# A graph layer on one core: a different share of column tiles, halved copies, small list loads, clearing by TensorE and another last stage

### What is the reference?

```python
msg_in = jnp.concatenate([x[src], edge_attr], axis=-1)
msg = jax.nn.relu(msg_in @ W_msg + b_msg)
summed = jax.ops.segment_sum(msg, dst, num_segments=n)
counts = jax.ops.segment_sum(jnp.ones((msg.shape[0],), x.dtype), dst, num_segments=n)
mean_msg = summed / jnp.maximum(counts, 1.0)[:, None]
h = jnp.concatenate([x, mean_msg], axis=-1) @ W_upd + b_upd
h = (h - mu) * jax.lax.rsqrt(var + LN_EPS) * gamma + beta
h = jax.nn.relu(h + x)
return _layernorm(x + h)
```

### What was edited?

Of four blocks, the fourth now has three column tiles and the others two; with three, GpSimd gathers 13 tiles instead of 14. VectorE and ScalarE each copy 128 columns for a block with two column tiles and 192 for one with three. The lists are read in loads of 4, 8 or 16 values, up to 24 values ahead, and VectorE's loads are put between the dependent operations of the node update (`between`). A block with three column tiles gets one more bias copy on VectorE. The PSUM bank is cleared by a TensorE product of zeros with one row, instead of a VectorE memset. Groups at the very end with fewer than four tiles of edges are cut to these. In the last stage, TensorE makes the own products of the last three node tiles ahead of its last sums, VectorE adds the bias to them earlier, the carry between the last banks takes two additions instead of three, and the updates of the last block are spread otherwise.

```diff
-COLUMN_TILES = (2, 2)
+COLUMN_TILES = (2, 2, 2, 3)
+LEAST_TILES = min(COLUMN_TILES)
 MOST_TILES = max(COLUMN_TILES)
 FIRST_COLUMN_TILE = TILES - MOST_TILES
 COLUMNS = MOST_TILES * P
-DVE_CHUNKS = (((16, 12),) * 4,) * 2
-ACT_CHUNKS = (((20, 16),) * 4,) * 2
-FIRST_COLUMN = tuple(COLUMNS - P * tiles for tiles in COLUMN_TILES)
-ACT_FIRST = tuple(FIRST_COLUMN[half] + sum(map(sum, DVE_CHUNKS[half])) for half in range(2))
-DVE_PARTS = tuple(sum(map(len, DVE_CHUNKS[half])) for half in range(2))
-ACT_PARTS = tuple(sum(map(len, ACT_CHUNKS[half])) for half in range(2))
+DVE_COLUMNS = {2: 128, 3: 192}
+AHEAD = 24
...
+        def dve_columns_of(b):
+            return DVE_COLUMNS[column_tiles(b)]
+        def act_columns_of(b):
+            return P * column_tiles(b) - dve_columns_of(b)
...
+        class ColumnList:
+            def __init__(self, eng, first, many):
+                self.eng, self.first, self.many = eng, first, many
+                self.values = []
+            def begin(self, b):
+                self.b, self.asked = b, 0
+            def load(self, count):
+                count = min(count, self.many(self.b) - self.asked, AHEAD - len(self.values))
+                if count > 0:
+                    at = self.first(self.b) + self.asked
+                    self.values += register_values(self.eng, column_at[0:1, self.b % 2, at:at + count],
+                                                   COLUMN_BASE, COLUMN_BASE + 4 * (n_nodes - 1))
+                    self.asked += count
+            def sixteenth(self, part):
+                count = self.many(self.b) // TILES
+                if len(self.values) < count:
+                    self.load(count - len(self.values))
+                to = COLS + (self.b % 2) * COLUMNS + self.first(self.b) + part * count
+                return [(4 * (to + e), self.values.pop(0) - COLUMN_BASE) for e in range(count)]
...
             def relu(b):
-                slot = (b + 1) % 2
-                at = ACT_FIRST[slot]
                 ahead = has_columns(b + 1)
                 if ahead:
-                    values = load_columns(slot, at, ACT_CHUNKS[slot][0][0])
+                    columns.begin(b + 1)
                 for s in range(GROUPS):
-                    chunks, following = chunks_of(ACT_CHUNKS[slot], s)
-                    for k in range(len(chunks) if ahead else 1):
-                        if ahead:
-                            copy_columns(slot, at, values)
-                            at += chunks[k]
-                        if k == 0:
-                            if s == GROUPS - 1 and has_columns(b + 2):
-                                act.wait_ge(columns_in[b % 2], 16 * column_blocks(b + 2))
-                            act.wait_ge(added[GROUPS * (b % 2) + s], b // 2 + 1)
-                            act.activation(msg[:, s, :], msg[:, s, :], ACT.Relu).then_inc(relu_done, 1)
-                        if ahead and k < len(following):
-                            values = load_columns(slot, at, following[k])
+                    if ahead:
+                        copy_columns(GROUPS * s + 0)
+                        columns.load(8)
+                        copy_columns(GROUPS * s + 1)
+                        columns.load(8)
+                    if s == GROUPS - 1 and has_columns(b + 2):
+                        act.wait_ge(columns_in[b % 2], 16 * lists_into(b + 2))
+                    act.wait_ge(added[GROUPS * (b % 2) + s], b // 2 + 1)
+                    used = tiles_used(GROUPS * b + s) * F
+                    act.activation(msg[:, s, 0:used], msg[:, s, 0:used], ACT.Relu).then_inc(relu_done, 1)
+                    if ahead:
+                        columns.load(8)
+                        copy_columns(GROUPS * s + 2)
+                        columns.load(8)
+                        copy_columns(GROUPS * s + 3)
+                        columns.load(8)
+                    if b == NB - 1:
...
+            def clear_segment(t):
+                pe.wait_ge(seg_copied, t + 1)
+                pe.matmul(banks[:, seg_bank(t), 0:2 * SEG], nothing[:, 0:P], nothing[:, 0:2 * SEG], start=True, stop=True,
+                          skip_group_check=True)
...
-                        pe.wait_ge(seg_zeroed, max(SEGMENTS, b + SEGMENTS - 2))
+                        pe.wait_ge(seg_zeroed, SEGMENTS)
                     sum_group(group - SUM_LAG, (s - SUM_LAG) % GROUPS, half if s >= SUM_LAG else 1 - half, block_places[s])
                     if s == 1 and b >= LAG + 1:
+                        clear_segment(b - LAG - 1)
                         update_tile(b - LAG - 1)
+                    if s == 2 and b == NB - 1:
+                        update_tile(b - LAG)
...
-            for k in range(SUM_LAG):
-                sum_group(NS - SUM_LAG + k, GROUPS - SUM_LAG + k, 1, last_places[k])
-            update_tile(UPDATES - 2)
-            update(UPDATES - 1, [products_of(t)[0] for t in range(REST)],
-                   lambda t: x_all[:, (NB - LAG + t) * NT:(NB - LAG + t + 1) * NT],
-                   lambda t: seg_last[:, t, 0, 0:NT], lambda t: seg_last[:, t, 1, 0:NT])
+            sum_group(NS - 2, GROUPS - 2, 1, last_places[0])
+            pe.wait_ge(second_step, SECOND * (UPDATES - 1))
+            for t in range(REST):
+                last = pe.matmul(banks[0:NT, PRODUCTS, t * F:(t + 1) * F], x_all[:, (NB - LAG + t) * NT:(NB - LAG + t + 1) * NT],
+                                 wu[:, 0, :], start=True, stop=True, skip_group_check=True)
+            last.then_inc(own_ready, 1)
+            sum_group(NS - 1, GROUPS - 1, 1, last_places[1])
+            pe.wait_ge(roll_done, UPDATES)
+            for t in range(REST):
+                pe.matmul(banks[0:NT, t, F:2 * F], seg_last[:, t, 0, 0:NT], wu[:, 1, :], start=True, stop=True,
+                          skip_group_check=True)
+                last = pe.matmul(banks[0:NT, t, 2 * F:2 * F + 1], seg_last[:, t, 1, 0:NT], ident[:, 0:1], start=True, stop=True,
+                                 skip_group_check=True)
+            last.then_inc(h_ready, 1)
...
+                def second(between=lambda: None):
                     dve.wait_ge(h_ready, n + 1)
-                    did(dve.tensor_scalar(inv[0:NT, 0:tiles], counted, 1.0, None, ALU.max))
-                    if r_free is not None:
-                        dve.wait_ge(fourth_step, r_free)
-                    did(dve.tensor_tensor(r, own, each_row(bias_upd), ALU.add))
-                    wait()
-                    did(dve.reciprocal(inv[0:NT, 0:tiles], inv[0:NT, 0:tiles]))
-                    wait()
+                    second_did(dve.tensor_scalar(inv[0:NT, 0:tiles], counted, 1.0, None, ALU.max))
+                    between()
+                    second_wait()
...
             def run_block(b):
-                slot_next = (b + 1) % 2
                 ahead = has_columns(b + 1)
-                at = FIRST_COLUMN[slot_next]
+                if ahead:
+                    columns.begin(b + 1)
+                    columns.load(8)
                 make_onehot(b)
                 if ahead:
-                    values = load_columns(slot_next, at, DVE_CHUNKS[slot_next][0][0])
+                    columns.load(16)
                 for s in range(GROUPS):
                     group = GROUPS * b + s
                     slot = group % RING
-                    chunks, following = chunks_of(DVE_CHUNKS[slot_next], s)
-                    for k in range(len(chunks) if ahead else 1):
-                        if ahead:
-                            copy_columns(slot_next, at, values)
-                            at += chunks[k]
-                        if k == 0:
-                            if s == GROUPS - 1 and has_columns(b + 2):
-                                dve.wait_ge(columns_in[b % 2], 16 * column_blocks(b + 2))
-                            dve.wait_ge(sums_ready, GROUPS * (b - 1) + s + 1)
-                            dve.wait_ge(z_ready, group + 1)
-                            if b < EARLY_BLOCKS:
-                                early_messages(group)
-                            else:
-                                dve.wait_ge(gathered[slot], 16 * gathers_into(slot, b))
-                                dve.tensor_tensor(msg[:, s, :], zp[:, group % ZRING, :], rows[:, slot, :], ALU.add)\
-                                   .then_inc(added[slot], 1)
-                        if ahead and k < len(following):
-                            values = load_columns(slot_next, at, following[k])
+                    if ahead:
+                        copy_columns(GROUPS * s + 0)
+                        copy_columns(GROUPS * s + 1)
+                    if s == GROUPS - 1 and has_columns(b + 2):
+                        dve.wait_ge(columns_in[b % 2], 16 * lists_into(b + 2))
+                    if s == GROUPS - 1 and has_columns(b) and column_tiles(b) > LEAST_TILES:
+                        bias_for_columns(slot, GROUP - column_tiles(b), GROUP - LEAST_TILES)
```

(148 more changed lines are left out.)

96 lines of the change are left out of this document (51 added, 45 removed).

### Where does the old version spend its time?

How to read it: one execution, slowest core, us unless ns; L and a number is a source line. 1 busy time by engine, 2 the same in 40 slices (tenths; PEclk the granted TensorE clock), 3 DMA queues, 4 the chain that set the end, 5 groups by cost and what they waited for, 6 DMA issues and landing times.

```text
span 1871.3 us, 53888 instructions
## 1 busy us (share of the span) xinstructions
PE 1586.8 (85%) x9686; PEld 1491.0 (80%) x9686; DVE 1620.7 (87%) x13212; ACT 1674.7 (89%) x14707; POOL 1393.2 (74%) x1478
## 2 busy tenths in 40 slices
PE   5988988988888988889888888898888888888886
PEld 5887877878787878878787878787887878787875
DVE  4489999988988898898888988988898889988986
ACT  0269999999999999999999999999999999999993
POOL 7777777777777777777777777777777777777773
PEclk8987577576767576675667576767666676767676
DMA  9744344344344344443444343443443443443442
GB/s 289 258 156 133 111 130 133 111 131 132 111 130 134 109 132 120 121 133 116 125 133 121 120 133 111 130 133 111 130 130 112 130 133 109 132 123 119 132 125 55
DMA packets 124543, 244.83 MB, mean 131 GB/s; under 512 B 44504, under 2 KB 83730, under 8 KB 110786
## 3 DMA queue, kind: packets, MB, share of 16 engines
q1 hardware_dynamic: 75337, 141.69, 22.8%
q0 software_dynamic: 46944, 96.24, 18.9%
q10 hardware_dynamic: 1921, 3.43, 0.6%
HBM read 228.12 MB, written 13.12 MB: 129 GB/s over the span
## 4 chain that ended last, share of the span: by engine, by line
ACT 78%; PE 7%; DVE 5%; issue 4%; ACTq 4%; DMA 1%; DVEq 0%; SPq 0%
ACT acc L464 64%; ACT msg L493 10%; ACTq L331 4%; ACT acc L473 2%; DVE acc L1063 2%; PE banks L665 2%; PE banks L690 2%; ACT stdev L454 2%; PE banks L641 1%; DMA acc<-xT 1%; PE banks L667 1%; DVE msg L1103 1%; DVEq L331 0%; PE banks L694 0%; PE banks L652 0%
## 5 line engine op out<-in xcount | busy, mean ns | idle before, releaser
L566 POOL DMA_INDIRECT rows<-y_rows,src_idx x1371 | 1299.5, 948 | 417.8 <-issue 417.8
L464 ACT ACTIVATE acc<-acc 128x4 uint8 x13968 | 1407.8, 190 | 48.2 <-issue 38.7
L1063 DVE COPY acc<-acc 128x4 uint8 x10864 | 878.0, 198 | 42.5 <-issue 36.7
L690 PE MATMUL banks<-acc,msg 128*128 128x48 f32 x3328 | 628.6, 350 | 246.9 <-ACT msg L493 219.2
L690 PEld LDWEIGHTS banks<-acc,msg 128*128 128x128 f32 x3328 | 609.4, 274 | 285.5 <-issue 284.3
L665 PE MATMUL banks<-wm,edge_buf 128*128 128x128 f32 x3328 | 704.9, 368 | 1.0 <-DVE acc L1133 1.0
L665 PEld LDWEIGHTS banks<-wm,edge_buf 128*128 128x128 f32 x3328 | 599.1, 264 | 17.6 <-issue 1.2
L493 ACT ACTIVATE msg<-msg 128x512 f32<-128x512 f32 x416 | 255.8, 615 | 57.7 <-DVE msg L897 33.4
L1103 DVE TENSOR_TENSOR msg<-banks,rows 128x512 f32<-128x512 f32 x404 | 274.6, 680 | 8.7 <-PE banks L665 6.2
L694 PE MATMUL banks<-acc,ones 128*32 128x48 bf16 x1664 | 130.0, 204 | 0.0
L667 PE MATMUL banks<-wm,acc 128*128 128x128 f32 x388 | 106.2, 370 | 0.0
(11 more groups left out here) (91 smaller groups left out, 755.9 us busy)
## 6 DMA issues: line engine op xcount, KB each, us to landing
edge_buf<-edgesT SPq DMA_DIRECT2D x104, 1024.0 KB
rows<-y_rows,src_idx POOLq DMA_INDIRECT x1371
acc<-xT SPq DMA_DIRECT2D x25, 256.0 KB, 5.5
y_rows<-acc SPq DMA_DIRECT2D x25, 256.0 KB, 5.3
xT_buf<-xT SPq DMA_DIRECT2D x102, 60.0 KB
x_buf<-x_rows SPq DMA_DIRECT2D x102, 60.0 KB
out<-out_buf SPq DMA_DIRECT2D x102, 60.0 KB
acc<-columns_of_blocks SPq DMA_DIRECT2D x97, 1.0 KB
```

What stands on the lines that cost most here:

```text
L464: ins = act.activation(x_bytes[:, 4 * to:4 * to + 4], x_bytes[:, bass.ds(value - COLUMN_BASE, 4)], ACT.Copy)
L566: pool.indirect_dma_start(into[:, j * F:(j + 1) * F], None, table, bass.IndirectOffsetOnAxis(ap=indices[:, tile:tile + 1].bitcast(U32), ax ...
L690: pe.matmul(seg_places[:, bass.ds(place, WINDOW)], msg[:, s, j * F:(j + 1) * F], onehot[:, half, GROUP * s + j, :], start=False, stop=(j = ...
L1063: ins = dve.tensor_copy(x_bytes[:, 4 * to:4 * to + 4], x_bytes[:, bass.ds(value - COLUMN_BASE, 4)])
```

### What were the times without the change?

| | before |
|---|---|
| median of 3 runs | 1875.25 us (1872.33 to 1877.38) |
| the profiled execution: own time, span | 1873.18 us, 1871.3 us |
| granted TensorE clock, mean | 0.687 |
| busy: PE, DVE, ACT, POOL | 85%, 87%, 89%, 74% |
| 1000 to 1500 us, busy: PE, DVE, ACT, POOL | 431.42, 448.59, 479.26, 378.41 us |
| chain that ended last: ACT, PE, DVE | 78%, 7%, 5% |
| of it the column copies of ScalarE (L464) and of VectorE (L1063) | 64%, 2% |
| idle of POOL ahead of gathers of src_idx (L566), released by issue | 417.8 us of 417.8 us |
| end of the last one-hot matmul to the issue of the last store | 1851.06 to 1867.27 us |

### What was expected?

VectorE was to become the bound: 17.45 + 2.5 - 0.34 = 19.6 us a block, less 1.2 us idle, 18.4 us; 0.8 us more over 97 blocks (78 us), about 3 us less at the end: 1950 us, range 1895 to 1995 us.

### Faster or slower?

The edit cost 13.7% of the run time.

| | before | after |
|---|---|---|
| median | 1876.32 us (4 runs) | 2133.68 us (2129.36 to 2135.4, 4 runs) |
| ratio to before, 95% interval | | 1.1372 [1.1346, 1.1397] |
| span of the profiled execution | 1871.3 us | 2127.6 us |
| chain that ended last | ACT 78%, DVE 5% | DVE 77%, ACT 0% |

The kernel became 257 us slower, 2.65 us for each of the 97 blocks for which columns are copied. First the busy time by windows of the changed kernel, in the same stretch as the earlier trace rows.

What follows compares the result with a forecast made beforehand.

Steps and rivals of the forecast that it cites:

- VectorE isn't a free engine: Middle of the run: VectorE alone would need about 17.45 us of a 17.6 us block, only 0.16 us being wait for ScalarE.
- VectorE's work: VectorE per block: 15.8 us busy before; 32 more copies add 2.5 us, the shed memset takes off 0.34 us.
- neither ScalarE nor GpSimd would be the bound: Per block: ScalarE keeps its 144 copies, GpSimd falls to 13.75 gathers, 17.2 us; VectorE at 18.4 us becomes the bound.
- the loads, hidden behind other operations, give back 1.2 us of the 1.65 us of idle time a block: VectorE's list loads: hiding them recovers 1.2 us a block, taking 19.6 to 18.4 us; waits between dependent operations stay.
- The last stage: End of the kernel, 16 us long: about 3 us less, as own products, bias and one addition leave its path.
- the forecast of 0.077 us: VectorE's column copies: four more lengthen a run from 0.95 to 1.26 us, so one costs 0.077 us, 32 cost 2.5 us.

### Why was the prediction right in direction and wrong in size?

Main cause of the outcome, 2133.68 us for 1876.32: VectorE, which was within about 0.2 us a block of being the bound, was given 32 more column copies a block, 144 for 112. Sixteen of them, moved over from ScalarE in the old kernel with nothing else changed, took it to 1998.51 us (125 us more), and the chain that ended last changed from 78% on ScalarE to 75% on VectorE. The rest comes with the third column tile: the changed kernel with two tiles everywhere took 1961.19 us in its one run, 172 us less than with three. These two come to 297 us; the other parts of the change take back some 37 us of it (1998.51 - 1961.19). With two tiles and 112 columns on VectorE, all other parts of the change in place and the list loads kept at multiples of four values, it took 1869.43 us against 1876.92 us, a little faster than before.

- That VectorE isn't a free engine: right. It had 10% idle time, but almost none of it was a wait for another engine; the idle time stood behind its own list loads and between dependent operations. After the change it carries 77% of the chain.
- VectorE's work, forecast as 15.8 us busy + 2.5 us for 32 copies - 0.34 us for the memset, 18.0 us a block: measured 18.2 us.
- The forecast that neither ScalarE nor GpSimd would be the bound: right. ScalarE waits 295.5 us ahead of its ReLUs for VectorE, and GpSimd has 313 us of idle time beyond its issue time, where it had none. The 24 gathers saved, 30 us at 1.25 us each, are lost in that.
- That the loads, hidden behind other operations, give back 1.2 us of the 1.65 us of idle time a block: this step failed. It left VectorE 0.45 us of idle time a block; the trace shows 2.1 us. The 1.2 us were not given back, and the idle time grew by another 0.45 us with the 32 columns. That is 1.65 us in 97 blocks, 160 of the 184 us by which the forecast of 1950 us was short; 0.2 us more busy time a block makes up nearly all of the rest.
- The last stage, forecast 3 us shorter: 16.2 us became 13.2 us.

What the runs showed in place of the failed step: reading a list value is work for VectorE's own queue, and a new column brings its value with it. A load of 4, 8 or 16 values took 0.34, 0.59 or 1.10 us, so 0.063 us a value and some 0.09 us a load. In the forecast a column cost its copy alone, 0.077 us. The loads together rose from 7.8 to 11.1 us a block. As long as the queue has copies ahead, they run during a load: with one load of 16 values in the old kernel, ten more copies started while it ran and VectorE then stood for 0.29 us. So the first 16 columns cost 0.081 us each in the kernel's time, near the forecast of 0.077 us; that is partly luck, since VectorE still had 0.16 us a block to spare, and counting these in it is 0.09 us. The third tile's cost 0.111 us each (172 us, 97 blocks, 16 columns a block). They fall almost wholly on the block ahead of it, in which 64 more are fetched and copied: it takes 25.3 us, the others 18.5 to 18.9 us, and every block of the kernel with two tiles everywhere 18.5 us. Why they cost more than the first ones isn't shown.

And a load put between two dependent operations isn't free. In the update, a load of 4 values (0.34 us) follows an operation of 0.29 us; it outlasts that operation, and the wait and the next operation queue behind it: 0.19 us of idle time ahead of each, where it was 0.03 and 0.1 us without the load. At two tiles and 128 columns, 41 us of waits ahead of two other operations vanished in 1000 us and some 36 us appeared ahead of the one-hot comparison and the statistics; VectorE's idle time a block at these operations and its copies went from 1.68 to 1.55 us. At two tiles and the old 112 columns it went from 1.41 to 1.28 us. Small loads gave back 0.13 us a block both times, and not 1.2 us. That the small loads were harmful is excluded as well: with VectorE's loads made large in the changed kernel it took 2187.5 us, 54 us more.

The page Perfetto Trace Analysis of the Trainium skill, section on DVE and Act engine instructions, says that the sequencer hands an instruction to a queue and goes on, while the engine takes it from there when it can. By that rule a load hides only behind work handed over before it, and the trace agrees: ten copies started during the load of 16 values, then came the gap of 0.29 us.

Halving alone isn't the whole cause. With three tiles and VectorE at 124 columns on average the kernel still took 1969.12 us, 100 us more than with two tiles and about the same split, now with ScalarE busy 99.6% of the time (498.17 of 500 us). The third tile takes a quarter of a gather, 0.31 us a block, from GpSimd and asks 32 copies, at 0.08 to 0.1 us each some 2.8 us a block, of two engines that had no room.

What wasn't tried: a third tile whose columns are copied over two blocks, so that each engine has fewer of them in the block ahead. Whether the even spread would lower its 0.111 us to the 0.081 us a column of the first sixteen stays open.

### What carries over to other kernels?

When several engines run near full, idle time is no room until it is shown to be a wait for somebody else; idle time behind an engine's own register loads and semaphores can grow with the work instead of taking it in, here from 1.65 to 2.1 us a block. Price moved work with everything that it drags along on its engine's queue (here the copy and its address), and compare that with what the relieved engine saves: 0.31 us on one engine for 2.8 us on two can't pay. Test the parts of a change alone: here the small parts win 7 us by themselves, and the whole change loses 257.

### What did the runs show of the hardware that was not expected?

- The time of a register load from SBUF depended on where in the list it began. Loads of 8 values took 0.54 us for ScalarE in the changed kernel. With two column tiles and 112 columns on VectorE, its runs of 9 copies made most of them begin at places that weren't multiples of four values, and they took 1.75 us; with the loads kept at multiples of four they took 0.55 us again, and the kernel's time fell from 3725.23 to 1869.43 us. Within the slow kernel VectorE had both kinds: its loads of 8 values took 0.59 to 0.60 us where they began at a multiple of four and 1.84 to 1.96 us where they didn't. Less 0.09 us a load, ScalarE's are about 0.06 us a value against 0.21 us. The page DMA: Bandwidth & Descriptors of the Trainium skill, section on latency and other measured facts, gives about 600 ns as the floor of a `tensor_load`; here loads of 4 values took 0.34 us, so the measurement decides.
- A load from a multiple of four costs its queue 0.063 us for each value, almost the 0.071 us at which VectorE starts one copy after another in the old kernel.
